# AdaLN block with an HGRN mixer and an 8-expert layer: part blocks read real rows in place of zero padding, and the last two batches run in another sequence

**Trace summary.** The page is one execution under the profiler, slowest core; times in us unless marked ns, Lnnn a source line. Parts: engine busy times, 40 slices in busy tenths (PEclk is TensorE's granted clock), DMA queues, the critical chain, the costliest instruction groups (busy, mean ns, idle before and its releaser), DMA issues. The chain is left out here.

```text
span 946.6 us, 24337 instructions
## 1 busy us (share of the span) xinstructions
PE 829.0 (88%) x6272; PEld 626.6 (66%) x6273; DVE 726.8 (77%) x2252; ACT 406.2 (43%) x721; POOL 533.6 (56%) x418
## 2 busy tenths in 40 slices
PE   4699998989899898999730799999999999999995
PEld 2355555556555554565520689989999999999994
DVE  3678988999999999989855457777777777777673
ACT  3166655766566567655410223232333333333231
POOL 1023467767677677666554156555555555555555
PEclk9699999999999999999755799999999999999998
DMA  5511365656666656535568467777777777777675
GB/s 157 143 62 64 82 196 179 169 159 136 185 168 174 178 195 143 168 130 164 150 194 307 111 121 145 137 137 142 147 140 138 135 138 136 146 143 138 134 126 69
DMA packets 108462, 139.22 MB, mean 147 GB/s; under 512 B 10240, under 2 KB 93440, under 8 KB 108432
## 3 DMA queue, kind: packets, MB, share of 16 engines
q0 software_dynamic: 30688, 52.45, 26.2%
q1 hardware_dynamic: 55040, 57.02, 25.0%
q10 hardware_dynamic: 22704, 29.41, 10.0%
HBM read 72.15 MB, written 66.69 MB: 147 GB/s over the span
## 5 line engine op out<-in xcount | busy, mean ns | idle before, releaser
L1349 POOL DMA_INDIRECT out_x<-arena x142 | 229.5, 1616 | 199.7 <-DMA out_x<-arena 88.4
L643 POOL DMA_INDIRECT sorted_x<-arena x128 | 131.9, 1030 | 44.6 <-issue 43.8
L1491 PE MATMUL bank<-WEH,arena 128*128 x568 | 154.8, 273 | 1.7 <-DVE arena L1433 1.7
L1475 PE MATMUL bank<-arena,WEH 128*128 128x256 f16 x568 | 155.7, 274 | 0.0
L1476 PE MATMUL bank<-arena,WEH 128*128 128x256 f16 x568 | 155.7, 274 | 0.0
L1477 PE MATMUL bank<-arena,WEL 128*128 128x256 f16 x568 | 155.6, 274 | 0.0
L1493 PE MATMUL bank<-WEH,arena 128*128 x568 | 154.8, 273 | 0.0
L1492 PE MATMUL bank<-WEL,arena 128*128 x568 | 154.8, 273 | 0.0
L1389 ACT ACTIVATE arena<-bank 128x512 f32<-128x512 f32 x142 | 83.3, 597 | 115.7 <-PE bank L1477 97.6
L1379 ACT ACTIVATE arena<-bank 128x512 f16<-128x512 f32 x71 | 42.4, 597 | 188.9 <-PE bank L1462 188.9
L1181 PE MATMUL bank<-arena,WFL 128*128 128x512 f16 x256 | 98.6, 385 | 0.0
(11 more groups left out here) (202 smaller groups left out, 1831.1 us busy)
## 6 DMA issues: line engine op xcount, KB each, us to landing
arena<-sorted_x ACTq DMA_DIRECT2D x71, 260.0 KB
arena<-sorted_x SPq DMA_DIRECT2D x71, 256.0 KB
X<-in_x SPq DMA_DIRECT2D x16, 512.0 KB, 12.4
arena<-in_w ACTq DMA_DIRECT2D x16, 512.0 KB, 4.3
out_x<-X SPq DMA_DIRECT2D x16, 512.0 KB, 4.3
arena<-mod_rows SPq DMA_DIRECT2D x16, 512.0 KB, 11.3
arena<-mod_rows SPq DMA_DIRECT2D x16, 256.0 KB, 3.4
sorted_x<-arena SPq DMA_DIRECT2D x5, 516.0 KB, 6.1
```

What stands on the lines that cost most here:

```text
L643: pool.indirect_dma_start(sorted_x, bass.IndirectOffsetOnAxis(ap=slots_b[s][:, i:i + 1], axis=0), buffer[:, i % J], None).then_inc(scatter ...
L1349: pool.indirect_dma_start(out, bass.IndirectOffsetOnAxis(ap=index[s][:, t:t + 1], axis=0), yo[s][:, t], None, compute_op=ALU.add).then_inc ...
L1475: nc.tensor.matmul(dst, WEH[:, cols], xh[s][:, m], start=m == 0, stop=False)
L1491: nc.tensor.matmul(dst, gh[r][:, f, tok], WEH[:, cols], start=f == 0, stop=False)
```

**Starting point.**

- median of 3 runs: 953.5 us (949.58 to 954.46)
- profiled execution: 948.44 us, its span 946.6 us
- TensorE busy: 829.0 us (88%)
- VectorE busy: 726.8 us (77%)
- GpSimd busy: 533.6 us (56%)
- ScalarE busy: 406.2 us (43%)
- DMA: 139.22 MB, mean 147 GB/s

**Computes.**

```python
sa, ca, ga, sb, cb, gb = ...                    # rows of silu(c) @ wmod, one of each per batch
h = layernorm(x) * (1 + ca) + sa
x = x + ga * mixer(h)                           # 3 projections, 4-tap causal conv, gated scan, rms, Wo
h = layernorm(x) * (1 + cb) + sb
rn = layernorm(h) * ln_gamma + ln_beta
probs = softmax(rn @ gate_w.T)                  # 8 experts
rw, sel = top_k(probs, 2)
x = x + gb * sum_over_the_two_experts(rw * (w2[e] @ gelu(w1[e] @ h)))
```

**Modification.** Four things change.

1. No padding is written at the end of the first stage. The last block of an expert reads the last 256 rows of that expert (region starts move up by 256 rows, and the 256 rows in front of each region are zeroed at the start, for an expert with fewer rows). Rows that the block before has handled, or that lie ahead of the region, are foreign; a new table `redirect` holds a spare output row for each of them, and the larger of it and the token number is taken as the index of the add.
2. The table between the stages gets more VectorE operations (`limit_step`, `tail`, `begin`, and three for each half of `redirect`), and loses the copy of the free rows and the clamp of `row`.
3. The gb rows of batches 14 and 15 come no longer by a broadcast DMA of 512 KB each, but by one of 128 KB into `mod_gb` and a ScalarE copy into the buffer's rows.
4. In the step of batch 15 VectorE does `attend` and `residual` of batch 15 earlier, GpSimd issues all eight scatters of batch 13 before the second norm's powers, and takes the power for batch 14's gate norm with them.

```diff
 # constants and set-up
-        sorted_x = nc.dram_tensor("sorted_x", [E * REGION + 2 * BLK, ROW], F32, kind="Internal").ap()
+        sorted_x = nc.dram_tensor("sorted_x", [E * REGION, ROW], F32, kind="Internal").ap()
-                nc.gpsimd.iota(base[:], pattern=[[REGION, E]], base=0, channel_multiplier=0,
+                nc.gpsimd.iota(base[:], pattern=[[REGION, E]], base=BLK, channel_multiplier=0,
...
+        def turned(n):
+
+            return isinstance(n, int) and n >= B - 2
 # SyncE, first stage
-                        if not final(c):
+                        if not turned(c):
                             wait_scattered(sp, c - 2, 1 - s)
                             gain_in.wait(sp, c - 1)
...
                             gain_rows(h2[1 - s], c, gain_in.sem)
-                    if final(b):
-                        u_lo.wait(sp, b)
-                        ssq_ok.wait(sp, b)
-                        gain_rows(h2_last, b, last_gain)
+                    if isinstance(c, int) and c in (1, B - 2):
+                        k = B - 2 if c == 1 else B - 1
+                        if k == B - 1:
+                            sp.wait_ge(last_gain, 1)
+                        sp.dma_start(mod_gb, mod_rows[k:k + 1, 3 * C:4 * C].to_broadcast([P, C])).then_inc(gb_in, 16)
...
-                sp.dma_start(empty[0], spare_rows).then_inc(spare_out, 16)
-                sp.dma_start(empty[1][:, :, 0:TOKEN], spare_rows[:, :, 0:TOKEN]).then_inc(spare_out, 16)
-                sp.dma_start(empty[1][:, :, TOKEN:PICK + 1], other_tag).then_inc(spare_out, 16)
-                sp.dma_start(empty[1][:, :, P1:ROW], spare_rows[:, :, P1:ROW]).then_inc(spare_out, 16)
+                for e in range(E):
+                    sp.dma_start(sorted_x[e * REGION:e * REGION + BLK, :].rearrange("(s p) c -> p s c", p=P),
+                                 spare_rows).then_inc(spare_out, 16)
...
                 steps(sp, step, ahead=4, behind=2)
-                sp.wait_ge(padding_ok, 1 + SUB)
-                sp.wait_ge(free_ok, 1)
-                for e in range(0, E, 2):
-                    first = sp.value_load(free_i[0:1, e:e + 1], min_val=0, max_val=E * REGION - BLK)
-                    sp.dma_start(sorted_x[bass.ds(first, BLK), :].rearrange("(s p) c -> p s c", p=P),
-                                 padding).then_inc(padded, 16)
-                sp.wait_ge(padded, 16 * E)
                 sp.wait_ge(stored, 16 * B)
 # GpSimd, first stage
-                        if final(d):
-                            pool.wait_ge(last_gain, 16)
+                        if turned(d):
+                            pool.wait_ge(last_gain, d - (B - 2) + 1)
...
                     if final(b):
 
                         rms_of(b)
-                        last_rstd3_of(c)
-                        scatter_begin(h2[s], range(0, 3))
-                        rstd2_of(b, False)
-                        scatter(h2[s], range(3, 2 * J))
+                        scatter_begin(h2[s], range(2 * J))
+                        rstd2_of(b, True)
                         return
 # ScalarE, first stage
+                    def last_gains(k, rows):
+
+                        act.wait_ge(gb_in, 16 * (k - (B - 2) + 1))
+                        nc.scalar.activation(rows[:, :, GAIN:ROW], mod_gb.unsqueeze(1).to_broadcast([P, J, C]),
+                                             ACT.Copy).then_inc(last_gain, 1)
...
                         for j in range(J):
                             normalise(j)
+                    if has(c) and turned(c) and not final(c):
+                        last_gains(c, h2[1 - s])
...
                             normalise(j, b, h2_last)
+                        last_gains(b, h2_last)
 
                 steps(act, step, behind=2)
                 nc.scalar.preload_act_table(ACT.Gelu)
-                act.wait_ge(padding_ok, 1 + SUB)
-                act.wait_ge(free_ok, 1)
-                for e in range(1, E, 2):
...
 # VectorE, first stage
-                        if isinstance(c, int) and c >= B - 2:
-                            dve.wait_ge(last_rstd3, c - (B - 2) + 1)
+                        if final(c):
+                            dve.wait_ge(last_rstd3, 1)
                         else:
                             rstd2.wait(dve, c + 1)
...
                         route()
+                        attend()
                         scale_h2()
                         shift_h2()
+                        residual()
                         statistics3()
-                        attend()
-                        residual()
                         statistics2()
-                        nc.vector.memset(padding, 0.0).then_inc(zeroed, 1)
                         offset2()
                         logits()
                         pick()
-                        fill_padding()
                         return
 # the table
-                nc.vector.tensor_copy(free_i, base[0:1]).then_inc(free_ok, 1)
-                table_link(nc.vector.tensor_scalar(cnt_i, cnt, float(BLK - 1), None, ALU.add))
+                table_link(nc.vector.tensor_scalar(cnt_i, cnt, -1.0, None, ALU.add))
...
-                table_link(nc.vector.tensor_scalar(row, row, float(E * REGION), None, ALU.min))
-                nc.vector.scalar_tensor_tensor(from_row, spare_f[0:1], float(BLK), row[0:1], ALU.mult,
-                                               ALU.add).then_inc(table_ok, 1)
+                table_link(nc.vector.tensor_tensor(limit_step[:, 0:E - 1], base[:, 1:E], base[:, 0:E - 1], ALU.subtract))
+                table_link(nc.vector.tensor_scalar(limit_step[:, E - 1:E], base[:, E - 1:E], -1.0, float(BLK), ALU.mult,
+                                                   ALU.add))
+                table_link(nc.vector.tensor_tensor(jumps, reached, limit_step.unsqueeze(1).to_broadcast([P, BLOCKS, E]),
+                                                   ALU.mult))
+                table_link(nc.vector.tensor_reduce(tail, jumps, AX.X, ALU.add))
+                table_link(nc.vector.tensor_scalar(tail, tail, base[:, 0:1], -float(BLK), ALU.add, ALU.add))
+                table_link(nc.vector.scalar_tensor_tensor(row, number[:], float(BLK), skipped, ALU.mult, ALU.add))
+                table_link(nc.vector.scalar_tensor_tensor(tail, row, float(BLK), tail, ALU.add, ALU.min))
+                table_link(nc.vector.scalar_tensor_tensor(begin, row, float(BLK + N), tail, ALU.add, ALU.subtract))
+                for i in range(SUB):
+                    table_link(nc.vector.tensor_scalar(past, begin, tokens[:, i:i + 1], None, ALU.is_gt))
+                    table_link(nc.vector.tensor_scalar(redirect_to, spare_f, float(BLK), tokens[:, i:i + 1], ALU.mult,
+                                                       ALU.add))
+                    table_link(nc.vector.tensor_tensor(redirect[:, :, i], past, redirect_to, ALU.mult))
+                nc.vector.tensor_copy(from_row, tail[0:1]).then_inc(table_ok, 1)
 # VectorE, second stage
-                        nc.vector.tensor_copy(index[r], xg[r][:, :, TOKEN_G]).then_inc(index_ok.sem, 1)
+                        nc.vector.tensor_tensor(index[r], xg[r][:, :, TOKEN_G], flat(redirect[:, bass.ds(i - 1, 1), :]),
+                                                ALU.max).then_inc(index_ok.sem, 1)
```

More of the change, by code:

```diff
@@ L162, in build @@
         assert at[0] <= SPARE_AT
-        KEPT_AT = ARENA - (J * C + J * 8 + 3 * J + 2 * SUB)
+        KEPT_AT = ARENA - (J * C + J * 8 + 3 * J)
         assert at[0] <= KEPT_AT
         at = [KEPT_AT]
-        other_tag = place(at, [SUB, 2])
         xn = place(at, [J, C])
@@ L191, in build @@
         pad_ok = sem("pad_ok")
-        spare_zero, spare_ok, spare_out = sem("spare_zero"), sem("spare_ok"), sem("spare_out")
+        spare_zero, spare_out = sem("spare_zero"), sem("spare_out")
         setup_dve = sem("setup_dve")
@@ L242, in _ @@
                 pool.wait_ge(spare_zero, 1)
[L243 to L249, removed]
             @block.scalar
@@ L424, in build @@
         slots_b = [place(at, [2 * J], I32) for _ in range(2)]
+        mod_gb = place(at, [C])
         assert at[0] <= KEPT_AT
@@ L437, in build @@
         at = [0]
-        padding = place(at, [SUB, ROW])
-        assert at[0] <= mixer_end
-        skipped, row = (place(at, [BLOCKS]) for _ in range(2))
+        skipped, row, tail, begin = (place(at, [BLOCKS]) for _ in range(4))
+        redirect_to, past = place(at, [BLOCKS]), place(at, [BLOCKS])
         reached, jumps = place(at, [BLOCKS, E]), place(at, [BLOCKS, E])
-        cnt, nblk, cum, jump, no = (place(at, [E]) for _ in range(5))
+        cnt, nblk, cum, jump, no, limit_step = (place(at, [E]) for _ in range(6))
         cnt_i = place(at, [E], I32)
-        free_i = place(at, [E], I32)[0:1]
-        assert at[0] >= 2 * 2 * M * HW // 2
+        assert at[0] <= 2 * 2 * M * HW // 2
+        at = [2 * 2 * M * HW // 2]
         h2_last = place(at, [J, ROW])
@@ L451, in build @@
         which_f = place(at, [BLOCKS])
```

(46 more changed lines are left out.)

**Forecast.** TensorE was taken to bound both stages, with the change acting between them where DMA engines are full. Terms 5.5 + 1 + 2.5 = 9 us took 953.5 to 944.5 us; the range was 938 to 949.5 us.

**Outcome.** The kernel now needs 1.2% less time.

| | before | changed |
|---|---|---|
| median of 9 runs each | 952.66 us (948.6 to 955.43) | 940.86 us (938.53 to 947.14) |
| ratio to before | | 0.9877 (0.9856 to 0.9898) |
| profiled execution, span | 948.44 us, 946.6 us | 940.86 us, 939.2 us |

The change takes 11.8 us off the median, 1.2%. In the profiled executions it is 7.6 us: the profiled one of before (948.44 us) was as fast as the fastest of its nine.

The account below looks back on a forecast made before the run.

Parts of the forecast that it names:

- The padding: Between the stages: without the eight padding writes of 516 KB the end moves from 521 to about 515.5, gaining 5.5 us.
- The longer table: Between the stages: costs about 4 us of VectorE, ending near 514 instead of 510, still under the scatters.
- The order of work: Before batch 14's picks: earlier attend and residual and no padding fill bring them and batch 15's gates about 1 us forward.
- The stop of GpSimd: Inside batch 14's scatters, 7.13 us: missing gb broadcasts may cure it, returning up to 6.3 us; counted 2.5, about 40%.
- The zeroing at the start: Start of the kernel: eight times 516 KB instead of twice, some 8 us more DMA; counted nothing, at most 2 us.
- The second stage: After the table: keeps its 71 blocks and its TensorE work, so no change.
- The slower case, 959 us: Larger zeroing delays the first batches and GpSimd's stop grows by as much again: 959 us; chance of slower 0.04.
- the two surer terms: Between the stages 5.5 us from the missing paddings, and before batch 14's picks 1 us from earlier attend and residual.

**Why the prediction was right, and where a step of it missed.**

Forecast were 944.5 us and a gain of 9 us; measured were 940.86 us against 952.66 us, a gain of 11.8 us (ratio 0.9877, 0.9856 to 0.9898). The main cause is the removal of eight padding writes of 516 KB between the stages, worth 6.2 to 6.5 us in the traces: without them the last scatter landed 3.06 us after its issue and no longer 9.24 us, and the second stage, which opens 2.2 us after that landing in every profile, opened that much sooner. The second cause is a stop of GpSimd in batch 14's scatters, which went from 7.1 to 2.1 us and brought 5.0 us. The sum missed most in this second term.

In what follows the slots of a batch are the row numbers by which GpSimd scatters it; the time given for them is the start of the VectorE cast that writes them.

- **The padding, forecast 5.5 us, measured 6.2.** The step was that the paddings' 4.1 MB keep the DMA engines full until the second stage opens, and that without them the end falls back on the last scatter, issued until 512.6 us and landed 3 us later. The way from batch 15's slots to the second stage went from 21.28 to 15.13 us. With only the writes put back, to a place that nothing reads, it was 21.63 us again. That kernel's ratio to before was 0.9989; it lost more than these 6.5 us explain, but by an amount uncertain by some 4 us. With only the padding, the table and the zeroing changed the ratio was 0.9954, a gain of 4.4 us (2.4 to 6.4). One thing the forecast did not see: the last scatter was the last to be waited for even before the change. It landed at 520.87 us, held up by the writes, and the second stage opened 2.18 us after it, as it does 2.19 us after it now. The small excess over 5.5 is this landing: the last scatter's instruction ends at 508.70 us now and the scatter has landed at 510.80 us, 2.1 us later and not 3.

- **The longer table, forecast 4 us of VectorE, hidden under the scatters.** It ends 12.57 us after the start of batch 15's slots (497.86 to 510.43 us) where the shorter one ended after 8.28 us (501.77 to 510.05 us), so 4.3 us more. It ends 0.3 us after the scatters' last packet but 0.4 us before their landing at 510.80 us, and GpSimd, which waits for that landing, is ready for the second stage only at 512.42 us. So it costs nothing, with some 2 us to spare; in the kernel with the writes put back, where the table ended 7 us before the last landing, the second stage opened after it by the same 2.19 us.

- **The order of work, forecast 1 us, measured 0.7.** From ScalarE's copies of batch 15's `u` to batch 14's slots it was 24.44 us and is 23.71 us. With the old order put back alone it was 25.04 us; the five profiles of the new order lie between 23.16 and 23.79 us, the three of the old between 23.95 and 25.04. The two groups lie only 0.16 us apart at their nearest, so the size is rough.

- **The stop of GpSimd, forecast 2.5 us as 40% of 6.3, measured 5.0.** This is the term that was mis-sized. The forecast saw that VectorE's logits of batch 15 waited 8.64 us for GpSimd, and was right to bound the gain by the gate scores from TensorE, but read the bound too high. In the kernel before the scores end at 491.60 us and the logits start at 496.95, so at most 5.35 us could return and not 6.3. Almost all of it did: the scores end at 492.70 us now, 0.35 us before the logits start. The forecast gave the cure a chance of four in ten only, because the DMA engines' mean share was 0.11 in the last four microseconds of the stop. That mean hid what mattered: the outstanding scatters' last packet ended at 490.28 us, and the stop at 491.94. In eight profiles the stop ended 0.3 to 1.7 us after the last packet of the scatters issued before it. A low mean share over 16 engines doesn't show that a given transfer has landed.

- **What shortened the stop.** The forecast named only the missing broadcasts of the gb rows. That was one of two parts: with the broadcasts put back alone the stop was 2.57 us, with the old order put back alone 2.12 us, with both 7.32 us, and the way from batch 14's slots to batch 15's then 19.88 us in place of 14.30. The long stop needs scatters that are issued late (the first at 472.10 us before, 465.16 us now) and two broadcasts of 512 KB in SyncE's queue that hold their packets up; that it is the lateness by which the old order contributes is read from the packets and was not tried by itself. By the traces either part of the change alone brings most of this gain: against the 19.88 us the way is 15.59 us with the new order alone and 14.30 us with the broadcasts gone alone. In total times the two kernels with one part undone lie at 0.992 and 0.993, between 0.9885 for the changed kernel and 0.9954 with both undone, and their intervals are too wide to say what one part alone is worth.

- **The zeroing at the start, forecast nothing, at most 2 us.** No cost shows in the trace: from 33 to 60 us the DMA engines move 254 GB/s in place of 123, and TensorE is busy for 24.18 us in place of 24.12. But a cost under 2 us isn't excluded: ScalarE's copies of batch 15's `u` start at 457.99 us in the one profile of before and between 456.7 and 460.2 us in the seven with the larger zeroing.

- **The second stage, forecast unchanged.** It took 423.6 us in the profile of before, and between 423.7 and 426.2 us in seven profiles of kernels whose second stage is the new one. All seven are above the one profile of before, by 0.1 to 2.7 us, so that a small cost of the new second stage is neither shown nor excluded; they differ by 2.5 us among themselves. Such differences account for part of why the two profiled executions differ by 7.6 us and the medians by 11.8.

- **The slower case, 959 us.** The forecast doesn't say how it adds up. With the zeroing's 2 us and a stop grown by another 7.1 us, against the 6.5 us of the two surer terms, it would be 956 us. No kernel measured here was slower than the one before.

What stays open is why GpSimd waits at this scatter at all. No semaphore of the program is waited for there. Even with nothing else in flight it stops for 2.09 us, until the single scatter before it has moved, while the scatters of batch 15 follow each other after 0.30 us. With eight more indirect DMAs issued in the set-up it stopped at the same scatter, so it isn't a matter of how many went before. Nor is a load of program code seen in it: in the changed kernel the recorded packets of the two instruction queues begin at 481.60 us and next at 496.24 us, none in the stop from 485.69 to 487.78 us. The stop kept its place in GpSimd's program in all eight profiles; whether it belongs to that place was not tried.

The Trainium skill says, in the page "Perfetto Trace Analysis", section "DMA Instruction — SWDGE (GPSIMD)", that the profiler's end of such an instruction is the end of making its descriptors and not of moving the data. The traces agree: the scatter that GpSimd ended at 484.80 us in the kernel before had packets moving until 490.28 us, beside those of its forerunners.

**What to carry to other kernels.**

Where every engine idles and the DMA engines are full just before a barrier, count the bytes that move before it, also those that only delay the transfer that is waited for; 4.1 MB of harmless padding cost 6 us here, and a table longer by 4.3 us on an engine with time to spare replaced them at no cost. An engine's unexplained stop at a DMA may end with the landing of its own earlier transfers, so look at who else uses the DMA engines in the microseconds before, and issue the transfers that matter ahead of bulk ones. Two changes that each remove one of two necessary conditions can't be priced by undoing one at a time: undo both as well.

**What the runs showed of the hardware that was not expected.**

GpSimd's indirect DMAs normally follow each other after 0.30 us without waiting for data (batch 15's eight did so in every kernel, with earlier ones in flight), but before the second scatter of batch 14 it stopped until all earlier ones had moved: 2.1 to 2.6 us with one scatter's 80 packets still to start, 7.1 to 7.3 us with 267 to 269. A second place looks like it. Before the 119th of the second stage's 142 adds GpSimd was idle for 3.6 to 4.1 us in all eight profiles and went on 1.8 to 2.2 us after its queue's last packet. In the kernel before the profile names nothing that it waited for there, where the waits for landings at the adds ahead took 2.3 us:

```profile
879.26 1.56 POOL L1349 DMA_INDIRECT out_x<-arena  x1 [3.64 <-issue]
```

With eight more indirect DMAs in the set-up this one too stands before the same add (3.70 us).

Broadcasts of 1 KB rows on another queue slowed 128-row scatters much more than their bytes suggest: between 474 and 478 us the kernel before began 34 packets (113 KB) of scatters beside 593 (571 KB) of SyncE's queue, where the changed kernel, whose SyncE queue was moving stores, began 188 (613 KB) beside 964 (923 KB).

And the end of the first stage has a fixed part: in all eight profiles GpSimd's drain instruction took 1.37 us after its last scatter had landed, and the second stage opened 2.17 to 2.19 us after the landing.
